# Attention maxima: negated before the turning, or split behind it by ScalarE and VectorE

### What does this kernel compute?

```python
# x (8, 224, 512), context (8, 750, 512), 16 heads of 32
scores = jnp.einsum('bhqd,bhkd->bhqk', qh, kh) / jnp.sqrt(jnp.float32(D_K))
probs = jax.nn.softmax(scores, axis=-1)
ctx = jnp.einsum('bhqk,bhkd->bhqd', probs, vh)
x = x + (ctx.transpose(0, 2, 1, 3).reshape(B, S, D_MODEL) @ wo.T + bo)
x = x + ffn(layernorm(x))          # three FP4 linear layers, SiLU gate
```

### What was edited?

The maxima are turned as they are, 112 x 8, and TensorE waits for the eighth maximum in place of the negation. Behind the turning ScalarE copies the rows with a scale of -1 into `row_hi` (float32r), and VectorE computes the low part from the same bank and `row_hi` into `row_lo`. The semaphore `mrow_ready` is now raised by VectorE. In VectorE's program the new operation stands at the plan's `turn`, where the negation stood right behind the last maximum. The zeros fall away, and the buffer for the sums' reciprocals becomes a view of `att_r`.

```diff
         half_sum = sb("half_sum", [CH, HG, 3 * SQ])
         ones = sb("ones", [CH, DK])
         identity = sb("identity1", [P, P])
-        mx, neg = sb("mx", [QT, 2 * HG]), sb("neg", [QT, 4 * HG])
-        zeros = sb("zeros", [QT, 2 * HG])
-        mrow = sb("mrow", [4 * HG, QT], F32R)
+        mx = sb("mx", [QT, 2 * HG])
+        row_hi, row_lo = sb("row_hi", [2 * HG, QT], F32R), sb("row_lo", [2 * HG, QT], F32R)
         att = sb("att", [P, 2, 2 * SQ])
-        recips = sb("recips", [P, EARLY_SUMS // HEAD_ROWS])
+        recips = att_r[:, :, :].rearrange("p c q -> p (c q)")[:, 0:EARLY_SUMS // HEAD_ROWS]
         wt = sb("wt1", [P, W_BATCH, 512])
         w_T = sb("w_T1", [P, 2, KC, P])
         quant = Quantiser(nc, sb, sem, "w", 512, 2)
...
                        for i in range(2)]
 
 
-        max_turned = max_banks[0:4 * HG, 1, 1, KH:KH + QT]
+        max_turned = max_banks[0:2 * HG, 1, 1, KH:KH + QT]
         side_banks = [ctx.enter_context(nc.psum_tensor(f"side_bank{i}", [P, 512], F32))
                       for i in range(2)]
 
...
 
             def stack_m(g):
 
-                for r in range(2):
+                for r, row in enumerate((row_hi, row_lo)):
                     dst = qstack[96 + r:97 + r, g, :, :].rearrange("o h (t q) -> o (h t) q", t=2)
-                    sp.dma_start(dst.bitcast(F32), mrow[2 * HG * r:2 * HG * (r + 1), :].bitcast(F32)
-                                 ).then_inc(m_stacked[g], 16)
+                    sp.dma_start(dst.bitcast(F32), row[:, :].bitcast(F32)).then_inc(m_stacked[g], 16)
 
             def load_items(b):
                 sp.dma_start(wt[:, :, :], w_items[bass.ds(b * W_BATCH + 1, W_BATCH)].rearrange(
...
             def row_of_maxima(V):
 
                 act.wait_ge(mT_done, V + 1)
-                nc.scalar.activation(mrow[:, :], max_turned, ACT.Copy).then_inc(mrow_ready, 1)
+                nc.scalar.activation(row_hi[:, :], max_turned, ACT.Copy, scale=-1.0).then_inc(row_hi_ready, 1)
 
             split_ctx(0)
             act.wait_ge(bk_loaded, 16)
...
             def maximum(V, h, t):
                 if h == 0 and t == 0:
 
-                    wait(dve, neg_ready, V)
+                    wait(dve, mT_done, V)
                 dve.wait_ge(tile_done, V * (2 * HG) + (2 * h + t + 1))
                 nc.vector.reduce_max(mx[:, 2 * h + t:2 * h + t + 1], max_banks[0:QT, t, :, 0:KH],
                                      AX.XY).then_inc(max_ready, 1)
...
                     nc.vector.tensor_tensor(half_sum[:, h, 0:SQ], half_sum[:, h, 0:SQ],
                                             half_sum[:, h, SQ:2 * SQ], ALU.add).then_inc(dve_sums_ready, 1)
 
-            def negate(V):
-
-                dve.wait_ge(max_ready, V * (2 * HG) + 2 * HG)
-
-                wait(dve, mT_done, V)
-                nc.vector.tensor_tensor(neg[:, 0:2 * HG].bitcast(F32R), zeros[:, :], mx[:, :],
-                                        ALU.subtract).then_inc(neg_hi_ready, 1)
-                dve.wait_ge(neg_hi_ready, V + 1)
-                nc.vector.scalar_tensor_tensor(out=neg[:, 2 * HG:4 * HG], in0=mx[:, :], scalar=-1.0,
-                                               in1=neg[:, 0:2 * HG], op0=ALU.mult,
-                                               op1=ALU.subtract).then_inc(neg_ready, 1)
+            def row_rest(V):
+
+                dve.wait_ge(row_hi_ready, V + 1)
+                nc.vector.scalar_tensor_tensor(out=row_lo[:, :], in0=max_turned, scalar=-1.0,
+                                               in1=row_hi[:, :].bitcast(F32), op0=ALU.mult,
+                                               op1=ALU.subtract).then_inc(mrow_ready, 1)
 
             def k_lo(g, bank, hh, count):
 
...
                     maximum(0, h, t)
                 if h % 2:
                     k_lo(V, h // 2, h // 2, 2 * V + h // 2 + 1)
-            negate(0)
+            row_rest(0)
             early_maxima(1, range(EARLY))
 
             def batch(b, last):
...
                     for op, *at in plan:
                         if op == "max":
                             maximum(b * G + (g + 1), *at)
-                            if at == [HG - 1, 1]:
-                                negate(b * G + (g + 1))
                         elif op == "fill":
                             n, kind, k, quarter = at
                             if kind == "K" and quarter == KC - 1:
                                 k_lo((g + AHEAD) % G, side(g, n, last), k,
                                      b * (2 * G) + (2 * (g + AHEAD) + k + 1))
+                        elif op == "turn":
+                            row_rest(b * G + (g + 1))
                         elif op == "scores" and g > 0 and at == [HG - 1, 1]:
                             head_sums(b, g, HG - 1, 0)
                         elif op == "scores" and g == 0 and at[1] == 1:
...
                     start=c == 0, stop=c == KC - 1)
 
             def turn_maxima(V):
-                pe.wait_ge(neg_ready, V + 1)
+                pe.wait_ge(max_ready, V * (2 * HG) + 2 * HG)
 
                 wait(pe, mrow_ready, V)
-                nc.tensor.transpose(max_turned, neg[:, :], identity[0:QT, 0:QT]
+                nc.tensor.transpose(max_turned, mx[:, :], identity[0:QT, 0:QT]
                                     ).then_inc(mT_done, 1)
 
-            pe.wait_ge(const_ready, 4)
+            pe.wait_ge(const_ready, 3)
             def first_keys(V, hh, c):
                 if c == 0:
 
```

More of the change, by code:

```diff
@@ L547, in attend @@
         tile_done, max_ready = sem("tile_done"), sem("max_ready")
-        neg_hi_ready, neg_ready = sem("neg_hi_ready"), sem("neg_ready")
-        mT_done, mrow_ready = sem("mT_done"), sem("mrow_ready")
+        mT_done, row_hi_ready, mrow_ready = sem("mT_done"), sem("row_hi_ready"), sem("mrow_ready")
         scores_done, probs_ready, sums_ready = sem("scores_done"), sem("probs_ready"), sem("sums_ready")
@@ L745, in _ @@
             pool.wait_ge(const_ready, 1)
-            pool.memset(zeros[:, :], 0.0).then_inc(const_ready, 1)
-            pool.wait_ge(const_ready, 2)
-            make_identity(pool, identity, const_ready, 2)
+            make_identity(pool, identity, const_ready, 1)
             def split_ctx(b):
@@ L777, in full_sums @@
                                         half_sum[:, h, SQ:2 * SQ], ALU.add).then_inc(sums_ready, 1)
-            pool.wait_ge(const_ready, 4)
+            pool.wait_ge(const_ready, 3)
             split_ctx(0)
@@ L968, in _ @@
             dve.wait_ge(bk_loaded, 16)
-            dve.wait_ge(const_ready, 2)
             for V in range(AHEAD - 1):
```

### What did one profiled run look like?

How to read it: one execution, slowest core, us unless ns; L and a number is a source line. 1 busy time by engine, 2 the same in 40 slices (tenths; PEclk the granted TensorE clock), 3 DMA queues, 4 the chain that set the end, 5 groups by cost and what they waited for, 6 DMA issues and landing times. The chain is left out here.

```text
span 1131.5 us, 21124 instructions
## 1 busy us (share of the span) xinstructions
PE 1045.3 (92%) x7004; PEld 874.3 (77%) x7004; DVE 799.3 (71%) x1215; ACT 515.9 (46%) x964; POOL 550.6 (49%) x452
## 2 busy tenths in 40 slices
PE   5977999999999999999999998387999999999996
PEld 5876888778778787787787866276888888888885
DVE  6946688677787886877878865588666666666643
ACT  3432554654645546546455445544333333333321
POOL 4010765864756658647566567244333333333311
PEclk9988999999999999999999997599999999999998
DMA  8666265364453652634536336610212122111000
GB/s 275 194 181 148 74 180 150 81 168 112 128 159 101 175 152 76 170 112 126 162 100 175 100 96 208 218 56 29 66 57 68 64 65 73 56 56 56 28 19 28
DMA packets 93213, 128.48 MB, mean 114 GB/s; under 512 B 13680, under 2 KB 52976, under 8 KB 93168
## 3 DMA queue, kind: packets, MB, share of 16 engines
q1 hardware_dynamic: 93168, 127.90, 39.2%
HBM read 63.53 MB, written 27.23 MB: 80 GB/s over the span
## 5 line engine op out<-in xcount | busy, mean ns | idle before, releaser
L920 DVE TENSOR_REDUCE mx<-max_banks 112x1 f32<-112x752 f32 x256 | 231.3, 933 | 77.4 <-PE max_banks L1027 77.0
L858 ACT ACTIVATE probs<-score_bank 125x448 f32<-125x448 f32 x384 | 202.9, 541 | 95.9 <-PE score_bank L1048 92.2
L1027 PE MATMUL max_banks<-kstack,qstack 96*112 96x376 f32 x512 | 137.5, 360 | 20.4 <-DVE mx L920 10.8
L1048 PE MATMUL score_bank<-qstack,kstack 98*125 98x224 f32 x768 | 152.3, 287 | 3.0 <-DMA qstack<-mrow 1.4
L1048 PEld LDWEIGHTS score_bank<-qstack,kstack 98*125 98x125 f32 x768 | 131.9, 191 | 22.5 <-ACT probs L858 7.0
L95 PE MATMUL gu_banks<-w_hi,yT_hi 128*128 128x512 f32 (+1 forms) x336 | 126.2, 376 | 2.5 <-DVE raw_buf L1525 2.5
L97 PE MATMUL gu_banks<-w_hi,yT_lo 128*128 128x512 f32 (+1 forms) x336 | 124.7, 371 | 0.0
L769 POOL TENSOR_TENSOR half_sum<-probs 125x448 f32<-125x448 f32 x72 | 83.7, 1162 | 77.3 <-ACT probs L858 77.3
L1027 PEld LDWEIGHTS max_banks<-kstack,qstack 96*112 96x112 f32 x512 | 77.8, 180 | 51.9 <-DVE mx L920 24.4
L147 POOL TENSOR_TENSOR code_h<-raw_buf,ninv_h 128x1408 f32<-128x1408 f32 x14 | 37.8, 2698 | 127.2 <-DVE ninv_h L139 127.2
L95 PE MATMUL side_bank<-ctx_hi,early_w 128*128 128x376 f32 (+1 forms) x256 | 88.4, 345 | 6.9 <-POOL ctx_lo L754 6.8
(11 more groups left out here) (135 smaller groups left out, 2396.7 us busy)
## 6 DMA issues: line engine op xcount, KB each, us to landing
kstack<-kT_hi SPq DMA_DIRECT2D x256, 93.8 KB, 2.2
raw_buf<-ctxT SPq DMA_DIRECT2D x8, 1500.0 KB, 7.0
kstack<-kT_lo SPq DMA_DIRECT2D x128, 93.8 KB, 2.2
qstack<-q_s SPq DMA_DIRECT2D x96, 112.0 KB, 2.3
w_s<-w_T SPq DMA_DIRECT2D x33, 256.0 KB, 2.2
wt<-w_items SPq DMA_DIRECT2D x8, 1024.0 KB, 5.6
early_w<-w_s SPq DMA_DIRECT2D x4, 1024.0 KB, 7.8
late_lo<-w_s SPq DMA_DIRECT2D x5, 768.0 KB, 7.2
```

Source lines behind the costliest of these rows:

```text
L858: nc.scalar.activation(probs[:, h, 2 * cp * SQ:2 * (cp + 1) * SQ], score_banks[(HALF * h + cp) % 2][0:CH, 0:2 * SQ], ACT.Exp, scale=SCORE_ ...
L920: nc.vector.reduce_max(mx[:, 2 * h + t:2 * h + t + 1], max_banks[0:QT, t, :, 0:KH], AX.XY).then_inc(max_ready, 1)
L1027: last = nc.tensor.matmul(max_banks[0:QT, t, s, 0:KH], qstack[0:96, g, h, t * QT:(t + 1) * QT], kstack[0:96, g, h, k0:k0 + KH], start=True ...
L1048: last = nc.tensor.matmul(score_banks[(HALF * h + cp) % 2][0:CH, k * SQ:(k + 1) * SQ], kstack[0:STACK, g, h, c * CH:(c + 1) * CH], qstack[ ...
```

### What were the times without the change?

| | before |
|---|---|
| measured time, median of 3 | 1132.91 us (1130.27 to 1133.41) |
| the profiled execution's own time | 1133.28 us |
| its span in the profile | 1131.5 us |
| PE (TensorE) busy | 1045.3 us, 92% |
| DVE (VectorE) busy | 799.3 us, 71% |
| POOL (GpSimd) busy | 550.6 us, 49% |
| ACT (ScalarE) busy | 515.9 us, 46% |
| copies of the turned maxima (L826) | 99.8 to 691.8 us, 32 of them |

### What was predicted before the run?

The prediction took TensorE, almost always busy in the attention stage, to be bound by where it stops. A later free bank, 12 us, less the negation's wait, 4.3 us, gave about 8 us slower: 1139 us, range 1129 to 1149.

### Did it help?

Change in run time: +1.8%.

| | before | changed |
|---|---|---|
| measured time, median | 1132.05 us | 1152.99 us |
| lowest and highest, 4 runs each | 1130.27 to 1133.41 us | 1151.31 to 1154.23 us |
| span of the profiled execution | 1131.5 us | 1151.8 us |
| PE busy | 1045.3 us | 1050.9 us |
| DVE busy | 799.3 us | 773.6 us |

The changed kernel is slower, by a ratio of 1.0177 (95% interval 1.0157 to 1.0197), although VectorE has 26 us less to do. Lines in the changed kernel are lower by 5 to 11: L915 is the maximum that was L920, L929 and L951 are the first half of the head sums and the low part of the keys (before L934 and L961), L821 is ScalarE's copy of the turned maxima (before L826), L943 is VectorE's new operation, L1016 the tiles of maxima (before L1027) and L1165 the products of probabilities and values (before L1176).

What follows compares the result with a forecast made beforehand.

Steps and rivals of the forecast that it cites:

- That the kernel gets slower, and where: TensorE's second early tile: bank free 1.3 us later, costing some 20 of 24 units with g > 0; slower 0.62.
- The size of the standstills: Units with g > 0: of 1.3 us delay, 0.69 us taken up at VectorE's maxima, about 0.6 us left, 12 us.
- the forecast of 8 us: Whole kernel: 12 us for the later bank less 4.3 us for the negation's wait, about 8 us slower.
- The gain from the shorter way to the turning: Ahead of the turning: TensorE's wait for VectorE's negation goes, at most 4.3 us in 7 units comes back.
- The strongest way to the other side: VectorE sets the pace in most units; shorter work ahead of last maxima lets TensorE run earlier, 1127 us; faster 0.18.

### Why was the prediction wrong in size?

The time went from 1132.05 to 1152.99 us, 20.9 us slower. The main cause is the place of VectorE's new operation in its program. It stands behind the head sums and the low part of the keys, and TensorE waits for it at the second early tile of maxima, which writes the bank that the operation reads. Added alone to the kernel before, such a late reading of the bank gave 1152.58 us; moved ahead of the head sums and keys in the changed kernel, the same operation gave 1136.13 us; without it the time was 1131.51 us. Some 9 of the 20.9 us are TensorE's half clock behind the standstills, for which the prediction had no term.

- **That the kernel gets slower, and where: right.** The prediction said that the bank comes free 1.3 us later, in some 20 of the 24 units with g > 0, and that units with g = 0 lose nothing. The trace shows standstills for the new operation of 27.7 us in 22 units, 1.26 us each on average, all with g > 0; in a unit with g = 0 VectorE waited for ScalarE (0.54 us). That the tile waits although it writes other columns of the bank is how the kernel's own semaphore sets it. The Trainium skill ("PSUM — Partial Sum Buffer", PSUM bank collisions raise a hardware error) has the rule that such a wait follows: PSUM is to be guarded by bank and quadrant of partitions, in the simple version by bank, and not by address. No run here breaks it.
- **The size of the standstills: about right, in part by luck.** The prediction took 0.6 us a unit as left over, 12 us in all, since 0.69 us of the 1.3 us would be taken up where TensorE waits for VectorE's maxima in any case. But 0.69 us was the wait of a weight load; the matmul at that place had stood still for 0.27 us. Over the stage the matmuls' waits for maxima fell from 8.5 to 1.5 us, so that 7.0 of the 27.7 us were taken up there; what took up the rest was not followed. With the standstills filled with unused matmuls, so that the work behind them still had to wait for VectorE but ran at the full clock, the time was 11.1 us over the kernel before. With the gain of about 2 us (below) added, the standstills cost some 13 us, an estimate from these two measurements.
- **The missing term: TensorE's clock.** This step failed. The prediction priced a standstill as the time that it lasts, and all work behind it by its rows of before, at the full clock; a fall of the clock had no term. In the changed kernel seven stretches at 1.2 GHz stand behind standstills, and in one of them 48 products of probabilities and values took 3.74 us in place of 2.48 us; the seven groups of products together were 9.0 us longer. Filling the standstills took away these drops and 9.2 us. With this term the forecast of 8 us becomes 17 us, and with the gain at about 2 us in place of 4.3 us it becomes 19 us, of the 20.9 us measured.
- **The gain from the shorter way to the turning: most likely counted at twice its size.** The prediction subtracted the whole wait for the negation, 4.3 us of weight loads. With the negation gone and nothing added behind the turning the kernel had a ratio of 0.9981 (0.9963 to 0.9999), about 2 us. The matmuls' own rows already said so: they waited 2.2 us for the negation, the rest was hidden behind the matmul that was still running.
- **The strongest way to the other side did not come.** The prediction held it possible that lighter work ahead of the maxima lets TensorE run earlier, for 1127 us. Measured without the low part, the lighter work was worth those 2 us.
- **What was not looked at: the second exit.** The low part also goes by DMA into the stacked queries. With the bank freed early by a second copy of ScalarE's, and the low part still late, the time stayed at 1151.81 us, with 9.9 us of waits for the rows' DMA. In the changed kernel this exit stays behind the first (0.7 us of waits). Freeing the bank early in this way mends nothing, although the low part itself took longer there, 0.69 us in place of 0.25 us, and what that adds was not tested apart.

What stays open is which standstill the clock falls behind. In the changed kernel 3.74 us of products followed standstills of 1.72 us in g = 1; with the late reading added to the kernel before, the products behind those were at full speed, and the slow ones came behind standstills of 1.4 us in g = 3. How the time of the kernel with the bank freed by a second copy is made up was not followed to the end either.

### What carries over to other kernels?

When a value that an engine makes for others is moved later in the kernel, look up what stands ahead of it in that engine's own program at the new place: its 0.25 us counted for little here, the 1 us of unrelated work ahead of it for 17 us. Follow every exit of the moved operation, the buffer that it frees and the data that it sends, since here freeing the buffer alone left the time where it was. And a new standstill of TensorE has to be priced with the clock behind it: here the half clock cost 9 us on top of 11 us for the standstills less the gain.

### What did the runs show of the hardware?

Standstills of 1.4 to 1.7 us in a stream in which TensorE otherwise seldom stopped were followed by the half clock once per batch element, while others of the same length were not. The kernel before kept the full clock from 109 to 681 us. Its one standstill of more than 1 us between 120 and 681 us, 1.35 us up to 679.80 us for GpSimd's sums, came shortly before its next half clock, at 682 us. With its standstills filled by matmuls whose result is overwritten, the changed kernel too kept the full clock from 109 to 695 us.

VectorE's first half of the head sums (125 x 448) took 1.54 us in the unit with g = 1 of the changed kernel, 1.56 us in that of the kernel before, and 0.67 us where it started behind the low part. So an operation's length can change with its place in the program; why it did here was not tested.
